# Zero fills between the weight splits, more edge-weight scatters in the first two stages, and the counts of the output projection in one row behind its last scatters

### What does this kernel compute?

```python
xn = _layernorm(x)                                   # x: 1250 nodes x 1024
W = zeros((1024, 1024)).at[row, col].add(edge_weight)  # 20000 edges, scatter-add
gnn = xn @ W.T + bias
q, k, v = xn @ Wq, xn @ Wk, xn @ Wv                  # 16 heads of 64
q, k = elu(q) + 1, elu(k) + 1
mix = (q @ (k.T @ v) / (q @ k.sum() + 1e-6)) @ Wo + bo
x = x + gnn + mix
x = x + int8_product(_layernorm(x), rhs)
# second layer: graph convolution normalised by degree over the same edges
# (a count matrix node x node), feature attention, 8 experts with top-2 routing
```

### What does the change do?

The zero fills of the four weight matrices are issued between the splits of the first items, one after the second, one after the third and two after the fourth. `linear_kv` issues 18 weight scatters behind the first half of edges and 12 behind each of six more (90 in all), `linear_out` 62, `out0` the last 8. In `out0` GpSimd first waits until the resident rows are ready, issues the 8, waits for all 160, signals it, and only then issues 12 counts in a row. `sparse` has no counts; the int8 product has 26, `vh` 50. The queue of SyncE loads the first two items of W behind the fifth store of the quantiser, not behind the eighth.

```diff
-W_LKV, W_LOUT = 12, 56
+W_LKV, W_LOUT = (18,) + (12,) * 6, 62
...
+                    def zero_weights(*chains):
+                        for c in chains:
+                            pool.dma_start(w_flat[c][0:D * D, :].rearrange("(p r f) o -> p r (f o)", p=P, f=256),
+                                           zero_row.rearrange("p (r f) -> p r f", r=1).broadcast_to([P, KT * 4, 256])).then_inc(w_zeroed, 16)
+
                     halve(0)
                     halve(1)
+                    pool.wait_ge(zero_in, 1)
+                    zero_weights(0)
                     halve(2)
+                    zero_weights(1)
                     halve(3)
-                    pool.wait_ge(zero_in, 1)
-                    for w in w_flat:
-                        pool.dma_start(w[0:D * D, :].rearrange("(p r f) o -> p r (f o)", p=P, f=256),
-                                       zero_row.rearrange("p (r f) -> p r f", r=1).broadcast_to([P, KT * 4, 256])).then_inc(w_zeroed, 16)
+                    zero_weights(2, 3)
                     pool.wait_ge(w_zeroed, 16 * CHAINS)
                     for h in range(PAIRS - 1):
                         pool.wait_ge(halves_done, h + 1)
-                        ed.add_weights(pool, range(W_LKV * h, W_LKV * h + W_LKV))
+                        ed.add_weights(pool, range(sum(W_LKV[:h]), sum(W_LKV[:h + 1])))
...
                         for n in range(count):
                             if n + 6 < count:
                                 load(n + 6)
+                            if n == 6:
+                                sp.wait_ge(*late)
+                                load(count)
+                                load(count + 1)
                             if n:
                                 quantiser.store(sp, n - 1)
...
                         quantiser.store(sp, KT - 1)
-                        sp.wait_ge(*late)
-                        load(count)
-                        load(count + 1)
                         return
...
                     else:
+                        pool.wait_ge(ready, k_tiles)
                         beside(pool)
...
-        COUNT_SHARES = {"out0": [2] * 5, "sparse": [0, 0, 0, 3, 0, 3, 0, 2], "ffn8": [24], "vh": [46], "fa": [1] * 72}
+        COUNT_SHARES = {"out0": [12], "sparse": [0] * 8, "ffn8": [26], "vh": [50], "fa": [1] * 72}
...
         def last_weights(pool):
-            for n, first in enumerate(range(7 * W_LKV + W_LOUT, ET, CHAINS)):
-                held["edges"].add_weights(pool, range(first, first + CHAINS))
-                counts_beside("out0")(pool, n)
+            held["edges"].add_weights(pool, range(sum(W_LKV) + W_LOUT, ET))
             for c in range(CHAINS):
                 pool.wait_ge(w_added[c], 16 * ((ET + CHAINS - 1 - c) // CHAINS))
             pool.sem_inc(w_all_added, 1)
+            counts_beside("out0")(pool, 0)
```

More of the change, by code:

```diff
@@ L952, in linear_out @@
             name = "lout"
-            W_FROM = 7 * W_LKV
+            W_FROM = sum(W_LKV)
             zero_row = early_row(EARLY_ROWS - 1)
```

### What did one profiled run look like?

One profiled execution on the slowest core, in us unless ns is written; L12 is line 12 of the kernel. 1 busy time (PEld: TensorE's weight loads), 2 busy tenths in 40 slices (PEclk: granted clock), 3 DMA queues, 4 the chain that ended last, 5 costly groups with the idle time before them and its releaser, 6 DMA issues. The chain is left out here.

```text
span 2580.1 us, 32093 instructions
## 1 busy us (share of the span) xinstructions
PE 2206.3 (86%) x12459; PEld 1934.3 (75%) x12459; DVE 1109.8 (43%) x1567; ACT 582.5 (23%) x930; POOL 1159.0 (45%) x670
## 2 busy tenths in 40 slices
PE   4998889859389687999999999995898982999997
PEld 4998878659388466999866666662798982889896
DVE  7577758636244685222155555554303104111111
ACT  4221213310020323000133333332101021222221
POOL 3087868533422435445378888884133100111111
PEclk9999989979699797999999999996999965999999
DMA  6654566588573112331367776775513159478962
GB/s 214 263 116 103 104 165 162 47 171 133 122 139 57 33 18 101 103 74 33 98 223 237 230 238 222 241 236 178 211 42 106 43 170 378 162 261 268 320 195 51
DMA packets 253526, 404.15 MB, mean 157 GB/s; under 512 B 145863, under 2 KB 170206, under 8 KB 247010
## 3 DMA queue, kind: packets, MB, share of 16 engines
q1 hardware_dynamic: 80556, 275.82, 31.4%
q0 software_dynamic: 148512, 58.56, 15.3%
q10 hardware_dynamic: 24342, 68.19, 7.9%
HBM read 250.16 MB, written 151.64 MB: 156 GB/s over the span
## 5 line engine op out<-in xcount | busy, mean ns | idle before, releaser
L76 PE MATMUL ps<-rh,wh 128*128 128x418 f32 x1344 | 505.4, 376 | 115.4 <-DVE rl L1474 76.9
L219 POOL DMA_INDIRECT cnt_flat<-edge_counts x160 | 326.7, 2042 | 371.5 <-DMA cnt_flat<-edge_counts 313.0
L77 PE MATMUL ps<-rl,wh 128*128 128x418 f32 x1344 | 482.7, 359 | 0.0
L78 PE MATMUL ps<-rh,wl 128*128 128x418 f32 x1344 | 481.5, 358 | 0.0
L76 PE MATMUL ps<-wh,rh 128*128 128x256 f32 x1280 | 372.7, 291 | 43.4 <-DVE xres L803 20.6
L211 POOL DMA_INDIRECT w_flat<-edge_weights x160 | 331.2, 2070 | 143.3 <-DMA w_flat<-edge_weights 51.4
L76 PEld LDWEIGHTS ps<-rh,wh 128*128 128x128 f32 x1344 | 259.6, 193 | 170.6 <-issue 121.3
L77 PE MATMUL ps<-wl,rh 128*128 128x256 f32 x1280 | 370.5, 289 | 0.0
L78 PE MATMUL ps<-wh,rl 128*128 128x256 f32 x1280 | 367.8, 287 | 0.0
L76 PEld LDWEIGHTS ps<-wh,rh 128*128 128x128 f32 x1280 | 249.4, 195 | 46.2 <-DVE xres L803 22.0
L77 PEld LDWEIGHTS ps<-rl,wh 128*128 128x128 f32 x1344 | 261.5, 195 | 7.4 <-issue 3.6
(11 more groups left out here) (343 smaller groups left out, 3395.2 us busy)
## 6 DMA issues: line engine op xcount, KB each, us to landing
raw<-moe SPq DMA_DIRECT2D x64, 512.0 KB, 5.2
moe_hi<-wh SPq DMA_DIRECT2D x64, 512.0 KB, 2.6
moe_lo<-wl SPq DMA_DIRECT2D x64, 512.0 KB, 4.1
expert_high<-moe_hi SPq DMA_DIRECT2D x16, 1376.0 KB, 14.3
expert_low<-moe_lo SPq DMA_DIRECT2D x16, 1376.0 KB, 18.3
w_flat<-small_rows POOLq DMA_DIRECT2D x4, 4096.0 KB, 26.3
raw<-w_flat POOLq DMA_DIRECT2D x24, 512.0 KB, 5.6
expert_high<-moe_hi SPq DMA_DIRECT2D x8, 1536.0 KB, 24.9
```

What stands on the lines that cost most here:

```text
L76: pe.matmul(out, lh, rh, start=first, stop=False)
L77: pe.matmul(out, lh, rl, start=False, stop=False)
L78: return pe.matmul(out, ll, rh, start=False, stop=last)
L219: pool.indirect_dma_start(out=cnt_flat[:, :], out_offset=bass.IndirectOffsetOnAxis(ap=self.c_index[:, t:t + 1], axis=0), in_=self.count[:, ...
```

### How long did it take before?

| | before |
|---|---|
| median of 3 runs | 2589.12 us (2587.22 to 2598.75) |
| profiled execution, its time | 2581.95 us |
| its span | 2580.1 us |
| TensorE busy | 2206.3 us (86%) |
| GpSimd busy | 1159.0 us (45%) |
| weight scatters (160) | 331.2 us, 2070 ns each, from 124.7 to 655.7 us |
| count scatters (160) | 326.7 us, 2042 ns each, from 531.7 to 1772.6 us |

### What happened to the run time?

The kernel needs nearly the same time, 0.37% more.

The kernel after takes 2601.64 us (median of 12 runs, 2588.76 to 2610.21), the kernel before 2588.28 us in the same comparison (12 runs, 2581.4 to 2601.23). The ratio on record is 1.0037, 95% interval 1.002 to 1.0053: slower by 0.37%, a small loss but clear of its interval.

The account below looks back on a forecast made before the run. TensorE is busiest but waits behind GpSimd's chain at the end of `out0`. Gains of 11 + 8 + 2 less costs of 5 and 2 make 14 us off 2589.1 us: 2575 us, range 2560 to 2592 us.

Parts of the forecast that it names:

- `linear_out` takes six more scatters in a pause of 13.7 us before its barrier, 1 to 2 us on: End of `linear_out`: six more weight scatters fit GpSimd's 13.7 us pause before the barrier, costing 1 to 2 us.
- much traffic: Pricing of lone counts in `out0`: 4 to 5 us in quiet stretches, 10 to 20 us beside much other traffic.
- `linear_kv` ends about 5 us later: `linear_kv`: six more scatters cost 15 us; edge waits of 4.5 and 0.9 us vanish, row starts some 4 us sooner.
- All weights have landed near 590 us, the 12 counts end near 670 us, the summing starts 10 to 12 us earlier: End of `out0`: counts at about 7 us each, items of W ready near 655 us, summing before 680.33 us; 11 us off.
- Fewer scatters beside the row fetches, 2 us off: Start of `out0`: fewer weight scatters run beside the row fetches, saving about 2 us.
- The 8 counts leave `sparse`, 8 us off: `sparse`: its 8 counts delay summing of later items; without them TensorE's waits of 4.16 and 3.81 us go, 8 us off.
- The way named as the strongest to the other side: Both early stages end 10 us later on GpSimd, counts end near 690 us, only `sparse`'s 8 us remain: about 2601 us.

### Why was the prediction wrong?

The forecast was 2575 us, 14 us less than before. Measured were 2601.64 us against 2588.28 us, slower by 0.37% (ratio 1.0037, 1.002 to 1.0053). The main cause: the change puts 12 more weight scatters before the barrier at the end of `linear_out`, and they are the slow ones. Edges that W has no place for go to spare cells behind the matrix, 4 bytes apart. The edges are sorted, so from about group 131 of 160 on all 125 adds of a group go there, and such a scatter lands after 19.0 us in the median, not after 4.8 us. The barrier opened about 52 us later, 6 us of it from the stage before. With the spare cells 256 bytes apart and nothing else altered, those scatters landed in 3.7 us and the kernel took 2530.85 us, 0.984 of the kernel before on that chip.

- **"`linear_out` takes six more scatters in a pause of 13.7 us before its barrier, 1 to 2 us on": this step failed.** The stage took 46.5 us more (178.6 us before, 225.1 us after, from its first product to that of `out0`). The prediction priced a scatter by what GpSimd takes to issue it, 2.3 us, where the landing of the one four before it set the pace. It also counted only the stage's own six: the six moved into `linear_kv` push the row on as well, so that twelve groups, all slow, came before the barrier. With the new split alone (and `out0` left with two rounds of scatters and counts instead of five), `out0` started at 577.9 us and the kernel took 1.66% more; with the old split put back into the kernel after, `out0` started at 517.8 us. The trace of before hinted at it. The rounds of four weights and two counts in `out0`, made of the same kind of group, began some 30 us apart (below), although the DMA engines moved only 34 GB/s from 640 to 660 us; the prediction put slow landings down to "much traffic". With the spare cells 256 bytes apart in the kernel before, the rounds began 15 to 20 us apart.

```profile
559.18 1.98 POOL L211 DMA_INDIRECT w_flat<-edge_weights  x1 [0.30 <-issue]
...
587.67 1.98 POOL L211 DMA_INDIRECT w_flat<-edge_weights  x1 [0.30 <-issue]
...
618.51 2.04 POOL L211 DMA_INDIRECT w_flat<-edge_weights  x1 [0.30 <-issue]
...
648.83 1.98 POOL L211 DMA_INDIRECT w_flat<-edge_weights  x1 [0.30 <-issue]
```

- **"`linear_kv` ends about 5 us later": right in its result.** It was 6.0 us. Its terms were both too small and made up for each other. The forecast was 15 us for six scatters, less 5.4 us of waits for edges and 4 us because the row starts sooner. With the old fills and the new split the next stage began at 360.3 us (13.3 us later than before), with the new fills and the old split at 342.0 us (5.0 us earlier), so the extra scatters cost 11 to 13 us and the earlier fills give back 5 to 7 us. The row of scatters started at 115.7 us, not at 124.7 us: 9.0 us sooner.
- **"All weights have landed near 590 us, the 12 counts end near 670 us, the summing starts 10 to 12 us earlier": times wrong, gain nearly right, in part by luck.** The stage began so late that the eight scatters were issued from 592.1 us on; being slow, they landed only at 652 us, the last count was issued at 705.6 us, and the summing started at 706.8 us instead of 680.3 us. Measured from the end of TensorE's products the wait still fell from 41.89 to 29.05 us, because the items of W were loaded before the last stores: before, the summing was held by their load, after, it followed the last count at once. So 12.8 us came off where 11 us were forecast. Counted from the start of `out0`, though, the summing began 128.7 us on instead of 154.8 us, 26.1 us sooner; that the products of this stage became 12.3 us shorter at the same time brought the wait near the forecast. With the cells apart, the last count was issued at 623.4 us and the wait fell to 18.93 us.
- **"Fewer scatters beside the row fetches, 2 us off": too small.** TensorE's stretch of `out0` was 12.3 us shorter. With the cells apart the kernel before got more than that with all its 20 scatters in place: there this stretch took 129.0 us instead of 146.9 us. So what cost the time was that they were slow, and not how many there were. The row fetches show it: ScalarE's three longest waits for fetched rows at the start of the stage were 8.0, 6.5 and 4.5 us before, and 3.7, 1.9 and 0.6 us with the cells apart.
- **"The 8 counts leave `sparse`, 8 us off": right, but not the whole gain.** 12.7 us came off. Both waits, 4.16 and 3.81 us, were gone: that is the 8 us. The rest is TensorE's own busy time, 111.2 us instead of 116.0 us for the same 577 products, at a granted clock of 0.98 instead of 0.93. Before, the clock stood at 1.00 (2.4 GHz, the higher of its two levels) from 730 to 770 us and at 0.91 in the mean from 770 to 845 us, where the two waits lie; after, it stood at 1.00 from 757 to 837 us. That the pauses brought it down is likely, but no run isolates it. The counts moved to the int8 product and `vh` found idle time as forecast: those stages did not get longer.

The way named as the strongest to the other side gave 2601 us, and that is nearly the measured time, but not by its reasons. It had both early stages end 10 us later. One ended 6 us later and the other 52 us, while `out0` and `sparse` gave back far more than the 8 us that it allowed.

Shown are the cost of the slow groups, their cause in the distance of the cells, and that the barrier stood behind them. That the barrier waits for the last scatter to land stands in no wait of the program, but the traces leave little else. In the kernel after, the last scatter was issued at 555.3 us and took 15.4 us to land, and the barrier opened at 572.9 us, 2.2 us after the landing. With the new split alone it was again 2.2 us, and there the last store of the stage had landed 26 us before the barrier opened.

### What carries over to other kernels?

Before scatters are moved, ask what each of them takes to land, not what it takes to issue, and whether all are alike: a break in the landing times in the middle of a row of equal instructions points to the data. Padding edges and edges out of range need a place to go; give each lane its own 256 bytes, since here this alone was worth 0.6% in the kernel before and 2.0% in the kernel after (nearer distances were not tried). A change that is good in itself (29 us here between the medians, once the cells lay 256 bytes apart) can measure as a loss because it pulls the slow part of a row in front of a barrier.

### What did the runs show of the hardware?

- An indirect accumulating DMA of 125 single floats landed in 3.7 us (median) when all its cells lay 256 bytes apart, and in 16.4 (before) and 19.0 us (after) when they lay side by side in 500 bytes, all from 469 to 514 us. Distances between 4 and 256 bytes were not tried, and the mechanism stays open. The Trainium skill, page "DMA: Bandwidth & Descriptors", section "Specifications", says that below 512 bytes the DMA engines do a read-modify-write. That fits adds that hinder their neighbours, but both layouts here are made of 4-byte adds, and no run shows it as the cause. The Trainium skill, page "DMA: Bandwidth & Descriptors", section "Rules for kernel authors", asks for unique indices within one such DMA; every layout here keeps to that, and no run tests it.
- Slow scatters hold up the other queues. On ScalarE's queue a 627 KB store landed after 20.0 us beside slow scatters, and two such stores after 3.2 us in the median where only the cells lay apart. The DMA engines were then counted busy for 0.76 of the time at 37 GB/s, against 0.20 at 23 GB/s (484 to 514 us, the kernel after and the same with the cells apart). A high DMA share at a low rate was the sign to look for:

```profile
484.00:514.00 30.00, 23.48 (x88) 17.11 (x87) 19.43 (x13) 11.03 (x17) 11.88 (x6) 0.82 0.76 37
```

```profile
484.00:514.00 30.00, 19.69 (x72) 13.38 (x70) 22.27 (x14) 9.21 (x16) 20.29 (x10) 0.94 0.20 23
```

The columns are the stretch and its length in us, the busy time of TensorE, its weight load, VectorE, ScalarE and GpSimd with their instructions, the granted TensorE clock, the DMA share and the GB/s.
